# Two expert layers and a linear attention as one program of the five engines, batch by batch

## What was changed

`experts`, `router`, `routed`, `combine` and `attention_b` go; one function `rest` with one block takes their place. What each engine does, in its order:

```diff
-        experts(..., 0, out, spent)
-        attention_b(...)
-        experts(..., 1, out, [])
+        rest(...)
+        # TensorE
+            score(0)
+            for b in range(1, B):
+                score(b)
+                turn_mask(b - 1)
+            turn_mask(B - 1)
+            find_slots(0)
+            run_experts(0)          # at its end the shared expert: 8 times sw1, gelu, sw2
+            project(0)
+            sum_kv(0)
+            for b in range(B):
+                attend(b)
+                if b + 1 < B:
+                    project(b + 1)
+                    sum_kv(b + 1)
+                finish(b)
+                score(B + b)
+                if b:
+                    turn_mask(B + b - 1)
+            turn_mask(2 * B - 1)
+            find_slots(1)
+            run_experts(1)
+        # ScalarE, after the first layer's router
+            run_experts(0)
+            for b in range(2):
+                root(b)
+                normalise(b)
+            project(0)
+            for b in range(B):
+                if b + 1 < B:
+                    project(b + 1)
+                finish(b)
+                if b + 2 < B:
+                    root(b + 2)
+                    normalise(b + 2)
+                root(b)
+                turn_x(B + b)       # normalises batch b for the second router, copies its transpose
+                squash(B + b)       # Sigmoid
+            run_experts(1)
+        # VectorE
+            for b in range(B):
+                choose(b)
+                select(b)
+            find_slots(0)
+            run_experts(0)
+            normalise(0)            # adds both planes of z, then the moments
+            invert_roots(0).then_inc(xa_centred, 1)
+            normalise(1)
+            invert_roots(1).then_inc(xa_centred, 1)
+            mask_kv(0)
+            for b in range(B):
+                attend(b)
+                if b + 2 < B:
+                    normalise(b + 2)
+                if b + 1 < B:
+                    mask_kv(b + 1)
+                add_y(b)
+                if b + 2 < B:
+                    invert_roots(b + 2).then_inc(xa_centred, 1)
+                find_moments(b)
+                invert_roots(b).then_inc(x_ready, 1)
+                if b:
+                    choose(B + b - 1)
+                    select(B + b - 1)
+            choose(2 * B - 1)
+            select(2 * B - 1)
+            find_slots(1)
+            run_experts(1)
+            for b in range(B):
+                combine(1, b).then_inc(out_ready, 1)
```

The selection works on one batch of 1,024 tokens, two halves of 512 columns, and merges its 2 x 48 keys with the 48 known from the batches before. `biased` and `chosen` are computed on GpSimd, the normalised rows on ScalarE:

```diff
-        keys = sb("keys", [P, T // 2])
+        keys = sb("keys", [P, GC])
+            def select(rb):
+                dve.wait_ge(mask_turned, rb + 1)
+                nc.vector.scalar_tensor_tensor(out=keys[:, :], in0=keyrow[:, :], scalar=float(-b * N), in1=YO[:, :], ...)
+                for r in range(CAP // 8):
+                    top = lists[:, u, CAP + r * 8:CAP + (r + 1) * 8]
+                    link(nc.vector.max(top, keys[:, :]))
+                    if r + 1 < CAP // 8:
+                        link(nc.vector.match_replace(keys[:, :], top, keys[:, :], -1.0))
+                    ...
+                link(nc.vector.tensor_copy(lists[0:E, u, 2 * CAP:], lists[E:, u, CAP:2 * CAP]))
+                known = lists[0:E, u, (0 if b else CAP):]
+                for r in range(CAP // 8):
+                    top = lists[0:E, 1 - u, r * 8:(r + 1) * 8]
+                    link(nc.vector.max(top, known))
+                    ...
```

The z loads wait for the scatters' own semaphores, and the shared expert is added to `X` by VectorE straight from PSUM:

```diff
+            def load_z(layer):
+                for c in range(B):
+                    for h in range(2):
+                        if c == 0:
+                            sp.wait_ge(scattered[h], 16 * (TILES // 2) * (layer + 1))
+                        sp.dma_start(z[h][:, batch(c), :], src[h][:, batch(c), :]).then_inc(z_loaded[c], 16)
-                    nc.gpsimd.tensor_tensor(z[1][:, batch(c), :], z[1][:, batch(c), :], shared_out[:, batch(c), :], ALU.add)
+                for q in range(NG):
+                    dve.wait_ge(so_ready, NG * layer + q + 1)
+                    nc.vector.tensor_tensor(xq, OP[q % 2][:, :].rearrange("p (t c) -> p t c", t=GT), xq, ALU.add)
```

More of the change, by code:

```diff
@@ L99, in build @@
                       sb("plane_of", [P, TILES]))
-        spent = []
         attention_a(nc, x, X, XT, mean_var, rstd, shift, ident, ident_in, causal_in, wqk_in, wv_in, wu_in, bu_in, zbuf,
[L103 to L125, removed]
+                    picks, [])
+        rest(nc, X, XT, mean_var, rstd, shift, ident, picks, wqB_in, wkvB_in, wpB_in, bpB_in, headmask_in,
+             rw_in, eb_in, w1_in, w2_in, sw1_in, sw2_in, keyrow_in, offs_in, out, table, zbuf)
 def layernorm(nc, X, mean_var, rstd, shift, tag, spent, prepare=None, meanwhile=None):
@@ L768, in _, with rest @@
             widen(NP)
[L771 to L792, removed]
+def rest(nc, X, XT, mean_var, rstd, shift, ident, picks, wqB_in, wkvB_in, wpB_in, bpB_in, headmask_in,
+         rw_in, eb_in, w1_in, w2_in, sw1_in, sw2_in, keyrow_in, offs_in, out, table, zbuf):
     ctx = ExitStack()
@@ L862, in _ @@
[L862 to L885, removed]
@@ L1125, in routed, with part @@
-        yq = [pb(f"yq{u}", [P, GC]) for u in range(2)]
-        mq = [pb(f"mq{u}", [P, GC]) for u in range(2)]
+        zed = sb("zed", [P, 2 * NT * C])
+        z = [zed[:, h * NT * C:(h + 1) * NT * C].rearrange("p (t c) -> p t c", c=C) for h in range(2)]
+        rows = zed[:, 0:TILES * TW].rearrange("p (t w) -> p t w", w=TW)
+        sums = zed[:, TILES * TW:TILES * (TW + P)].rearrange("p (t c) -> p t c", c=P)
+        used = 0
+        stretch = sb("stretch", [P, 9500])
+        def part(*shape):
+            nonlocal used
+            n = 1
+            for d in shape:
+                n *= d
+            flat = stretch[:, used:used + n]
+            used += n
+            names = "abcd"[:len(shape)]
+            if len(shape) == 1:
+                return flat
+            return flat.rearrange(f"p ({' '.join(names)}) -> p {' '.join(names)}",
+                                  **{names[k]: shape[k] for k in range(len(shape))})
@@ new lines, in rest @@
+        same = part(TILES, P)
+        before = part(EG, P)
+        xs = part(2, W3)
+        hid = part(2, MG, 2, CAP)
+        ys = part(2, GT3, P)
+        hidden = part(2, 2, GC)
+        used = 0
+        xa = part(2, BT, C)
+        xb = part(2, N)
+        kk = part(BT, C)
+        vv = part(BT, C + 1)
+        qT = part(N)
+        kv = part(W)
+        ksum = part(1)
+        zz = part(BT, HB)
+        o = part(BT, C)
+        oT = part(N)
+        T2 = ctx.enter_context(nc.psum_tensor("T2", [P, 2 * GC], F32))
@@ new lines, in rest @@
+        PJ2 = ctx.enter_context(nc.psum_tensor("PJ2", [P, 2 * GC], F32))
+        OP = [ctx.enter_context(nc.psum_tensor(f"OP{u}", [P, GC], F32)) for u in range(2)]
+        KV = ctx.enter_context(nc.psum_tensor("KV", [P, GC], F32))
+        YO = ctx.enter_context(nc.psum_tensor("YO", [P, GC], F32))
+        TB = [T2[:, u * GC:(u + 1) * GC] for u in range(2)]
+        PJ = [PJ2[:, u * GC:(u + 1) * GC] for u in range(2)]
+        KY = [KV, YO]
+        loaded = sem("loaded")
+        w_loaded = sem("w_loaded")
@@ new lines, in rest @@
+        prepared = sem("prepared")
+        dve_step = sem("dve_step")
+        spread_ready = sem("spread_ready")
+        rooted = sem("rooted")
+        x_ready = sem("x_ready")
+        xn_ready = sem("xn_ready")
+        xn_stored = [sem(f"xn_stored{u}") for u in range(2)]
+        turned = sem("turned")
+        turn_copied = sem("turn_copied")
+        logits = sem("logits")
+        scored = sem("scored")
+        biased_ready = sem("biased_ready")
+        mask_ready = sem("mask_ready")
@@ L1128, in routed @@
+        mask_turned = sem("mask_turned")
+        keys_ready = sem("keys_ready")
+        chosen_ready = sem("chosen_ready")
+        total_ready = sem("total_ready")
+        weights_ready = sem("weights_ready")
+        w_stored = [sem(f"w_stored{u}") for u in range(2)]
+        merged_ready = sem("merged_ready")
+        merged_turned = sem("merged_turned")
+        slots_ready = sem("slots_ready")
         gathered = [sem(f"gathered{g}") for g in range(EG)]
         scattered = [sem(f"scattered{u}") for u in range(2)]
-        hid_cleared = sem("hid_cleared")
@@ L1140, in routed @@
+        z_loaded = [sem(f"z_loaded{c}") for c in range(B)]
+        out_ready = sem("out_ready")
+        out_done = sem("out_done")
+        xa_centred = sem("xa_centred")
+        xa_ready = sem("xa_ready")
+        pj_ready = sem("pj_ready")
+        pj_copied = sem("pj_copied")
+        kv_ready = sem("kv_ready")
+        kv_masked = sem("kv_masked")
+        op_ready = sem("op_ready")
+        o_ready = sem("o_ready")
         y_ready = sem("y_ready")
-        y_scaled = sem("y_scaled")
-        y_summed = sem("y_summed")
@@ L1147, in _ @@
         @block.gpsimd
         def _(pool):
-            for t in range(TILES):
```

(310 more changed lines are left out.)

803 lines of the change are left out of this document (239 added, 564 removed).

## The computation

```python
x = x + attn_a(layernorm(x))      # 4 x 1024 tokens of 128, 16 heads of 64, causal softmax
x = x + ffn(layernorm(x))
x = x + attn_b(layernorm(x))      # 16 heads of 8, linear
x = x + ffn(layernorm(x))

def attn_b(x):                    # q, k = relu
    z = 1.0 / (einsum('bhd,bhdn->bhn', k.sum(-1), q) + eps)
    context = einsum('bhdn,bhen->bhde', v, k)
    return (einsum('bhde,bhen->bhdn', context, q) * z) @ w_proj.T + b_proj

def ffn(x):                       # E = 64 experts, 6 per token, CAP = 48 slots per expert
    scores = sigmoid(x @ router_weight.T)
    top_idx = top_k(scores + expert_bias, 6)
    probs = scores[top_idx] / sum(scores[top_idx])
    # each expert takes the first CAP tokens that chose it, in the order of the tokens
    y = gelu(xs @ w1) @ w2        # per expert, xs gathered
    out = zeros.at[token].add(y * probs)
    return out + gelu(x @ sw1.T) @ sw2.T    # shared expert
```

## The kernel as it stood

| what | value |
|---|---|
| median of three runs | 1755.75 us |
| the profiled execution's own time | 1760.68 us |
| its span in the profile | 1758.9 us |
| first attention, to about | 1255.5 us |
| first gather issued | 1358.6 us |
| first layer's z added to X from | 1452.0 us |
| second gather issued | 1644.1 us |
| busy in the whole span: PE, DVE, ACT, POOL | 84%, 61%, 50%, 41% |

### Profiler output for the unedited kernel

The page is one execution under the profiler, slowest core; times in us unless marked ns, Lnnn a source line. Parts: engine busy times, 40 slices in busy tenths (PEclk is TensorE's granted clock), DMA queues, the critical chain, the costliest instruction groups (busy, mean ns, idle before and its releaser), DMA issues. The chain is left out here.

```text
span 1758.9 us, 36739 instructions
## 1 busy us (share of the span) xinstructions
PE 1485.0 (84%) x11896; PEld 1129.9 (64%) x11896; DVE 1070.8 (61%) x2084; ACT 886.3 (50%) x1922; POOL 721.0 (41%) x432
## 2 busy tenths in 40 slices
PE   4799999999999999999999999999558702857780
PEld 2577777777777777777777777777446402645550
DVE  5466676666766656666666666676559307458613
ACT  2466666666666666666666666666313201212210
POOL 2543344433445334453334543344221753122474
PEclk8799999999999999999999999999858856976755
DMA  6110000000000000000000000000160333012136
GB/s 233 52 34 17 16 16 16 22 27 16 16 16 16 33 16 16 16 16 33 16 16 16 16 33 16 16 16 16 25 169 12 59 49 81 1 44 60 45 37 152
DMA packets 73988, 67.28 MB, mean 38 GB/s; under 512 B 13536, under 2 KB 64736, under 8 KB 73696
## 3 DMA queue, kind: packets, MB, share of 16 engines
q1 hardware_dynamic: 64736, 58.96, 11.0%
q0 software_dynamic: 9216, 7.87, 3.2%
HBM read 29.85 MB, written 20.19 MB: 28 GB/s over the span
## 5 line engine op out<-in xcount | busy, mean ns | idle before, releaser
L613 ACT ACTIVATE probs<-S,negmax 128x640 f32<-128x640 f32 (+7 forms) x512 | 379.7, 742 | 348.0 <-DVE negmax L700 332.8
L700 DVE TENSOR_REDUCE negmax<-S 128x1 f32<-128x640 f32 (+7 forms) x512 | 386.2, 754 | 261.1 <-PE S L459 256.2
L752 POOL TENSOR_TENSOR KL<-KT,KH 64x1024 fp32r<-64x1024 f32 x132 | 324.4, 2457 | 107.6 <-ACT KH L572 92.4
L476 PE MATMUL TP<-ident,probs 128*128 128x128 f32 x2320 | 355.2, 280 | 9.1 <-ACT PT L589 8.4
L476 PEld LDWEIGHTS TP<-ident,probs 128*128 128x128 f32 x2320 | 256.6, 141 | 159.0 <-issue 144.7
L489 PE MATMUL O<-PT,V 128*64 128x128 f32 x4668 | 313.1, 279 | 0.0
L456 PE MATMUL S<-KH,Q 128*128 128x512 f32 (+3 forms) x768 | 302.0, 393 | 10.6 <-POOL KL L752 10.6
L745 POOL TENSOR_TENSOR Q<-QT,Q 64x1024 fp32r<-64x1024 f32 x66 | 156.6, 2373 | 360.2 <-ACT Q L572 338.1
L677 DVE COPY PT<-TP 128x512 f32<-128x512 f32 (+3 forms) x386 | 203.3, 555 | 152.2 <-PE TP L476 148.7
L489 PEld LDWEIGHTS O<-PT,V 128*64 128x64 f32 x4668 | 250.9, 137 | 20.5 <-issue 5.6
L456 PE MATMUL S<-KL,Q 128*128 128x512 f32 (+3 forms) x768 | 255.6, 345 | 0.0
(11 more groups left out here) (178 smaller groups left out, 1734.2 us busy)
## 6 DMA issues: line engine op xcount, KB each, us to landing
xb<-XT SPq DMA_DIRECT2D x32, 512.0 KB, 3.2
zbuf<-zero_tile SPq DMA_DIRECT2D x16, 528.0 KB, 5.2
z_f<-zbuf SPq DMA_DIRECT2D x16, 512.0 KB, 7.3
wqk<-wqk_in SPq DMA_DIRECT2D x32, 128.0 KB, 2.0
table<-xn_f SPq DMA_DIRECT2D x8, 512.0 KB, 4.0
wu<-wu_in SPq DMA_DIRECT2D x33, 64.0 KB, 2.7
X<-x_in SPq DMA_DIRECT2D x4, 512.0 KB, 5.8
keyrow_f<-keyrow_in SPq DMA_DIRECT2D x4, 512.0 KB, 6.0
```

Of the source, the lines that this page charges most:

```text
L476: last = nc.tensor.transpose(TP[n % 2][:, (k - a) * P:(k - a + 1) * P], probs[:, h, pi % 2, k * P:(k + 1) * P], ident[:, :])
L613: nc.scalar.activation(probs[:, h, i % 2, 0:w], S[h][:, 0:w], ACT.Exp, bias=negmax[:, i % 2, h:h + 1], accum_out=rowsum[:, u, i, h:h + 1]) ...
L700: nc.vector.tensor_reduce(out=negmax[:, i % 2, h:h + 1], in_=S[h][:, 0:(i + 1) * P], op=ALU.max, axis=AX.X, negate=True).then_inc(max_read ...
L752: nc.gpsimd.tensor_tensor(KL[rows, par, h, :], KT[OWN[h], :], KH[OWN[h], par, h, :].bitcast(F32), ALU.subtract).then_inc(k_split, 1)
```

## Forecast, written ahead of the run

No engine was taken to be full after the first attention; VectorE's in-order work and waits were to set the middle. The terms 7 - 6 + 9 + 8 + 5 - 3 = +20 gave about 1776 us, range 1748 to 1802.

## On the chip

New time over old: 1.012, so slower.

The changed kernel takes 1778.67 us (median of four runs, 1775.78 to 1782.81) against 1758.13 us (the kernel before, with a fourth run of 1760.52 us beside the three above): ratio 1.012, 95% interval 1.0088 to 1.0152, so about 20 us slower. The profiled execution took 1778.07 us with a span of 1776.3 us, 17.4 us more than the span of before.

| stretch | before | after | difference |
|---|---|---|---|
| up to VectorE's first instruction behind the first attention | 1258.2 | 1260.1 | +1.9 |
| from there to the first gather | 100.4 | 105.7 | +5.2 |
| first gather to the first z added to `X` | 93.4 | 98.5 | +5.0 |
| first z to the second gather | 192.1 | 206.2 | +14.1 |
| second gather to the end | 114.8 | 105.9 | -8.9 |

The account below looks back on a forecast made before the run.

Parts of the forecast that it names:

- VectorE's queue: Middle: VectorE carries attend, layernorm and selection in order, waiting for projections, logits and mask; near 45 us a full batch.
- the middle: First z batch to second gather, 192 us before: stages summed to 201 us, so 9 us more, before the clock's 8 us.
- clock term: Second attention: interleaved PE work may fall from 0.94 of the clock towards the expert stretch's 0.50; 8 us added.
- the savings: Z loads waiting on the scatters alone save about 3 us twice; the last join without GpSimd gives 3 us back.
- the shared expert: Now behind the last sums, it outlasts the scatters if the experts keep the low clock: 5 us more on average.
- The 7 us lost in the first router: First layer's selection: four batches at about 18 us of VectorE work each come out about 7 us longer than before.
- The strongest way to the other side: Projections and logits run during selection, 33 us a batch, high clock, shared expert hidden: about 1735 us; chance of faster 0.19.

## Looking back

### Why the prediction was right

The forecast was 20 us slower, 1776 us; measured are 20 us and 1778.67 us. Direction and size hold, and the main step, VectorE's queue, is shown. Several of the other terms were right for another reason than the one given, or missed and cancelled, so that the sum came out this near is partly luck: the middle with its clock term was forecast 17 us longer and was 14.1, the savings and the shared expert together 4 us shorter and were 3.9, and in neither is it the terms as stated that add up.

The main cause is as foretold: in the middle, from the first z to the second gather, VectorE carries attention, layernorm and selection in one order and waits for TensorE. That stretch was summed as 24 us to the first attention, 30, 45, 45 and 35 us for the four batches and 22 us for the last selection, 201 in all. The trace has 26.8, 30.8, 44.5, 45.3, 36.3 and 22.4: 206.2 us, against 192.1 before. VectorE does less work there than before (124.6 against 131.1 us) and waits more (81.6 against 61.0). The wait that decides is the one for the turned mask: TensorE had the next batch's transposes and logits queued ahead of it, 5.8 us three times. With the mask turned first and nothing else changed, the stretch took 189.8 us at the same VectorE work, and the whole kernel 1759.85 us, level with before (ratio 0.9996, 0.9976 to 1.0016). These 16.4 us of the middle are the main cause of the 20 us.

The Trainium skill, "TensorE: Matmul & The Clock Gate", section "Architectural detail", calls VectorE's queue a strict FIFO. The trace agrees: VectorE stood idle 9.86 us for the second batch's attention while the adding of the fourth batch's z, whose loads had all been issued 50 us earlier, stood behind it. That wait is longer than each of the three for the mask, and on TensorE the attention stood behind the first batch's transposes and logits; no run tried it ahead of them.

The 20 us are a balance, and the wait is not its only large entry. Leaving out the merges of the lists took 10.9 us off the router and 10.8 us off the middle. The other price is the shared expert behind the experts, which makes the kernel depend on TensorE's clock there.

For a lower clock in the attention the forecast added 8 us. The clock did fall, from 0.94 in the old attention to 0.66 over the middle, and it costs something: eight products of the attention took 2.29 us at 0.50 and 1.22 us at 1.00. But the batches came out as summed without the 8 us, and no run holds the clock apart from the waits, so the term is not shown. Of the 5 us beyond 201 more than half lie before the first attention (26.8 us instead of 24).

The 7 us lost in the first router were put down to the selection by batches. The size was near (5.2 us), the reason was wrong: from the first choice to the gather took 78 us after and 79 before. VectorE worked 68.6 us of it after and 59.6 before, but the old router left it idle for 19.3 us and the new one for 9.4. What was lost is the start: VectorE waited 7.6 us for twelve loads of weights before the first layernorm. Without that wait the first gather came 7.7 us earlier.

The shared expert was priced at 5 us on average, on the condition that the experts keep the low clock. With that clock it cost 12.7 us in the first layer (measured by leaving it out), and 7.4 us in the second; with the clock rising in the last groups of the second layer, as in the changed kernel's profile, 1.7 us. At the full clock it hides: in an execution with it the shared expert was done 7 us before the first z, and the stretch from the first gather took 86.8 us, close to the 85.8 us without the shared expert at the low clock. So the clock's 10 to 12 us there and the shared expert's 12.7 us are the same time, and the average hid two cases.

The savings by the z loads and the last join were put at 9 us. Where VectorE waited for z, it came 8.3 us after the last scatter's issue in either layer instead of 13.8 and 13.6, so the earlier loads are worth some 5 us each, not 3; but in the changed kernel's profile the shared expert, done after them in both layers, swallowed that. The end, from the second gather on, gave 8.9 us, but at a clock that rose; in the execution that kept the lower clock through those experts it took 111.7 us, 3.1 us less than the 114.8 of before.

The strongest way to the other side was a batch at VectorE's own 33 us, the clock high and the shared expert hidden, 1735 us. With the mask turned first, two of ten runs took 1745 us; the one of them that was profiled had the full clock and hid the shared expert, and its two full batches took 39.2 and 39.6 us.

What stays open is why one execution gets the full clock in the experts and the next doesn't; no run here isolates it. Projections ahead of the attention from the third batch on alone, which saved 6.8 us of wait there, were not timed by themselves.

### What to carry to other kernels

When stages are put into one program, read each engine's order as a queue: whatever stands ahead of the piece that the busiest chain waits for is on that chain, even if it is work for later. Move a short producer (here 0.65 us of mask turning, which held VectorE up 5.8 us three times) ahead of the long work that nobody waits for yet. Work moved "into a gap" is free only if the gap is longer than the work at the lowest clock that the engine shows there: the shared expert hid at 1.00 and cost 12.7 us at 0.50.

### What the runs showed of the hardware that was not expected

The experts' loop ran at a clock of 0.50 with TensorE shown busy 35.75 of 40 us, and at 1.00 in an execution of a nearly identical program with 36.47 of 40 us: the same loop, 7.08 us a group against 4.37. The Trainium skill, "TensorE: Matmul & The Clock Gate", section "Part 1: The HAM clock gate", says that the engine is at half its clock until activity releases it, and that the moment varies from run to run. The two levels agree with these rows, but the variation here is a whole loop: in the changed kernel's profile the clock stood at 0.50 from 1380 to 1430 us, in the other execution at 0.94 and then 1.00 over the same time.

Eight ACTIVATEs of 128 columns with scale and bias from memory took 3.19 us. One took 0.48 us on average, more than the 0.38 us of a plain copy of 256 columns; whether that lies in the scale and bias or in the input's place, the runs do not separate.
